# Attention of a fused block on one core: maxima of the next pair at the head of each pair, one projection per side, and crossing, copies and maxima row by DMA

## The chip, the cores and the metric

One core of one Trainium2 chip runs the whole kernel. The metric is the device time of one execution in microseconds. TensorE (PE), its weight loads (PEld), VectorE (DVE), ScalarE (ACT), GpSimd (POOL) and the queue of SyncE (SP), which issues the plain DMAs, work side by side and wait for each other through semaphores.

## What is computed

The input is 16 sequences of 512 rows of 256. With `xn` the layer-normed input, the output is `x + attention(xn) + experts(xn)`. The attention has 16 heads of 64 and low-rank projections; the experts are eight two-layer networks, to each of which an equal share of the rows is assigned by a greedy choice.

```python
h = layernorm(xn) * ln_scale + ln_bias
c_q, c_kv = h @ w_down_q.T, h @ w_down_kv.T            # 128 wide each
q, k, v = (c_q @ w_up_q.T, c_kv @ w_up_k.T, c_kv @ w_up_v.T)   # split into 16 heads of 64
q, k = rope(q), rope(k)    # (e, o) -> (e cos - o sin, e sin + o cos), e and o neighbours in the head
attn = softmax(q k^T / 8)
out = attn v @ w_out.T + xn
```

## The kernel before

Three stages follow each other: layer norm with the expert scores, attention, experts. The change lies in the attention stage and in the rounding of its weights in the first. The attention stage goes through 16 sequences (`b`), two to a turn of a loop (`each_pair`: even and odd), and in each through 8 pairs of heads (`p`, with `g = 8 b + p` counted through). The work of a pair is spread over three pairs in time.

- Two pairs ahead: **projection and rotation**. `project` (L471 and below) makes q and k of pair `p + 2` in the one PSUM bank `xb`, with three matmuls (`mm3`, L436 to L438: high and low parts in fp32r). Each side is made twice, `qA` and `qB` (`kA`, `kB`), the second with weights whose neighbouring columns are swapped. `rotate` (L878, DVE) multiplies them by the cosine and by the signed sine table; `sum_q` and `sum_k` (POOL, L998, L1005) add the two products into `qr` and `kr`.
- One pair ahead: **rounding, rests and maxima**. `rounded` and `rounded_k` (ACT, L661 to L670) write the fp32r parts of `qr` and `kr` into `qC`, `kA` and `kB`; a head's 64 rows of q stand twice in `qC`, and those of k stand in `kA` and `kB`. `k_rest` (DVE, L861) and `q_rest` (DVE L866, POOL L991) write the remainders. `maxima(g, p, j)` (PE L496, j = 0 to 3) multiplies q and k into the bank pair `mb`, and `reduce` (DVE L870) takes the row maxima, negated, into `mx`. `mb` is one buffer, so each maxima group waits for the reduction of the one before. `maxima_rows` (PE L501) transposes `mx`, and `row_maxima` (DVE L884) spreads the 8 rows with the mask `own` into 8 rows of `qD`.
- The pair itself: **scores, exponentials, products**. `scores(b, g, p, kt)` (PE L513, L514; kt = 0 to 3) takes the ring of two bank pairs; the second matmul has the negated maxima as extra rows. `exps` (ACT L678) reads the ring. `times_v` (PE L524) accumulates into `po`. `add_half` (POOL L1012) adds the probabilities of two kt, and `denominators` (PE L534) sums them over the partitions into `xb`.
- One pair later: `den_rows`, `reciprocals`, `normalise` (DVE L893 to L906). After pair 7, `out_pair` (PE L557) makes the output, and DVE adds it to the residual (L954); SP stores it (L422). Then `values` (PE) and the ACT copies L688 make V of the next sequence.

**The order** on each engine is written out by hand in a `body` per engine. On PE a pair is: scores 0, scores 1, maxima 0, qA, maxima 1, scores 2, qB, maxima 2, scores 3, kA, the routing's total, maxima 3, kB, maxima_rows, (transposes of the next sequence in pair 4, its latents in pair 5), the routing's list sums, times_v 0 to 2, denominators, times_v 3. `xb` is shared by projections, denominators and the routing's sums, in the order of `x_order`, one after the other.

**The routing** (the assignment of rows to experts) is woven into DVE's order: a first part at the head of a pair (`route_first`), a total summed by PE (`total`, L544) and taken by DVE (`take_total`), and a second part at its end (`route_second`). It runs in 14 of the 16 pairs of a turn, not in the last two, and nearly not in the last two sequences.

SP only loads and stores the rows of a sequence.

Of the kernel before, what the change touches and what calls it, by code (L numbers as in the profile page):

```python
# [14 lines left out]
P = 128  # L15
S = 512
# [19 lines left out]
def layer_norm_stage(nc, t, a, B):  # L36
# [8 lines left out]
    with ExitStack() as c:  # L45
# [3 lines left out]
        for n in (*(f"{w}{k}" for w in ("x_loaded", "stored") for k in range(4)), "stats_ready", "aggr_ready", "rows_ready", "z_ready", "base_ready",  # L49
# [16 lines left out]
               (("wq", [P, 2, H * DH]), ("wk", [P, 2, H * DH]), ("wv", [P, H * DH]), ("wd", [P, KD, 2, L]))}  # L66
# [5 lines left out]
            (t["cos"][:], a["cos"]), (t["sin"][:], a["sin"]), (t["own"][:], a["own_tile"]),  # L72
# [179 lines left out]
def attention_stage(nc, t, a, B):  # L252
# [18 lines left out]
    with ExitStack() as c:  # L271
# [6 lines left out]
        wq, wk, wv, wd, wo, cos, sin, own, gb = [t[n] for n in ("wq", "wk", "wv", "wd", "wo", "cos", "sin", "own", "gb")]  # L278
# [5 lines left out]
        rot = sb("rot", [P, 4, S])  # L284
# [7 lines left out]
        mx = sb("mx", [P, MROWS])  # L292
        probs = sb("probs", [P, 2, TQ, 2, S])
# [30 lines left out]
        mt_full, m_rows = sem("mt_full"), sem("m_rows")  # L324
# [3 lines left out]
        hi_ready, kb_ready = sem("hi_ready"), sem("kb_ready")  # L328
# [12 lines left out]
        PV0, O0, OUT0, STORED0 = 2, 1, 1, 16  # L341
# [16 lines left out]
        def x_order(kind):  # L358

            order = []  # L360
            for p in range(PAIRS):
                ahead = p + 2 < PAIRS or kind != "odd_last"
                order += [(w, p + 2) for w in ("qA", "qB", "kA")] if ahead else []
                order += [("total", p)] if kind in TOTALS and TOTALS[kind] + p < SUMS else []
                order += [("kB", p + 2)] if ahead else []
# [14 lines left out]
        def x_uses(i, odd, last):  # L380

            before = 8 + (X_EVEN + X_ODD) * i + ((X_EVEN_LAST if last else X_EVEN) if odd else 0)
            return before, ("odd" if odd else "even") + ("_last" if last else "")
# [15 lines left out]
        WHAT = {"qA": (wq, 0, 0), "qB": (wq, 1, 0), "kA": (wk, 0, 1), "kB": (wk, 1, 1)}  # L399
# [4 lines left out]
        def _(sp):  # L404
            def load_z(b):
                sp.dma_start(zr[:], t["rows_by_seq"][b][:, :, 0:D]).then_inc(z_loaded, 16)

            def body(i, odd, last_two):
                b, last = 2 * i + odd, last_two and odd == 1
                if not last:  # L410

                    sp.wait_ge(res_stored, 16 * b + STORED0)
                    sp.sem_inc(reload, 1)
                    load_z(b + 1)

                    sp.wait_ge(ring_full, ring_at(b, "z") + 1)
                else:
                    sp.wait_ge(res_stored, 16 * b + STORED0)
                sp.sem_inc(reload, 1)
                sp.dma_start(zr[:], t["rows_by_seq"][b][:, :, D:2 * D]).then_inc(res_loaded, 16)  # L420
# [5 lines left out]
            sp.sem_inc(res_stored, STORED0)  # L426
            each_pair(sp, body)
# [3 lines left out]
        def _(pe):  # L431
# [39 lines left out]
            def project(n, what, p, seq):  # L471
# [3 lines left out]
                if p % PAIRS == 0 and what == "qA":  # L475
                    pe.wait_ge(clo_ready, seq + 1)
                    pe.wait_ge(chi_ready, seq + 1)
                w, swap, which = WHAT[what]
# [4 lines left out]
            def maxima(g, p, j, b=None):  # L483
# [4 lines left out]
                if j == 0 and p:  # L488
                    pe.wait_ge(m_rows, g)
# [989 lines left out]
```

## Time and profile before

| | us |
|---|---|
| median of 3 runs | 3395.17 |
| lowest, highest | 3388.63, 3403.9 |
| the profiled execution | 3401.81 |
| its span, first to last instruction | 3400.0 |
| PE busy | 2886.4 (85%) |
| DVE busy | 2308.9 (68%) |
| POOL busy | 1518.0 (45%) |
| ACT busy | 1463.6 (43%) |

Busy times are unions over the span. Matmuls overlap in the pipeline and their ends are modelled. The granted clock is TensorE's, 1.00 for 2.4 GHz and 0.50 for 1.2 GHz. A row of the order of time has the start, the duration, the engine, the line and in brackets how long the engine had been idle and who released it.

### The profile page before, as it was taken

To read this page: it belongs to the slowest core of one execution; us is meant where nothing else is said; L and a number is where in the kernel's file an instruction comes from. 1 tells how busy PE (TensorE), PEld (TensorE's weight loads), DVE (VectorE), ACT (ScalarE), POOL (GpSimd) and SP (SyncE) were. 2 spreads that over 40 slices of the span, in tenths; PEclk is the share of its full clock that TensorE was granted. 3 is DMA by queue.
4 is the path that set the end of the run, shared out by engine and by line. 5 is a ranking of instruction groups with operands and counts; after the bars stand their busy time and mean duration, and the time that the engine had idled before them with its cause. 6 is when DMAs were issued, how large, how long until landed. Compare 5 with 4: busy or idle time off the path is not lost. (4 is left out here: it accounts for less than half of the span.)

```text
span 3400.0 us, 40779 instructions
## 1 busy us (share of the span) xinstructions
PE 2886.4 (85%) x12466; PEld 1801.7 (53%) x12466; DVE 2308.9 (68%) x3526; ACT 1463.6 (43%) x1959; POOL 1518.0 (45%) x945
## 2 busy tenths in 40 slices
PE   4578888888888888888888888888888998598887
PEld 1244545454545454545454545454545454477777
DVE  4468686868686858685868586868686757265665
ACT  3445454535454545454535354545444544122322
POOL 2135353435353535343535343535343757444543
PEclk8789999999999999999999999999999999799999
DMA  6300000000000000000000000000000000323231
GB/s 229 136 1 7 13 7 14 7 13 7 14 7 13 7 14 7 13 7 14 7 13 7 14 7 13 7 14 7 13 7 13 7 13 1 96 83 108 82 109 38
DMA packets 77829, 100.81 MB, mean 30 GB/s; under 512 B 16689, under 2 KB 60593, under 8 KB 77361
## 3 DMA queue, kind: packets, MB, share of 16 engines
q1 hardware_dynamic: 67248, 72.97, 6.6%
q0 software_dynamic: 10368, 25.21, 2.3%
q8 instruction: 109, 1.79, 0.2%
q14 instruction: 104, 0.84, 0.1%
HBM read 64.57 MB, written 33.59 MB: 29 GB/s over the span
## 5 line engine op out<-in xcount | busy, mean ns | idle before, releaser
L1012 POOL TENSOR_TENSOR at_halves<-at_probs 128x1024 f32<-128x1024 f32 x256 | 608.4, 2377 | 546.6 <-ACT at_probs L678 393.6
L678 ACT ACTIVATE at_probs<-at_ring 128x1024 f32<-128x1024 f32 x512 | 511.8, 1023 | 645.1 <-PE at_ring L514 645.1
L870 DVE TENSOR_REDUCE at_mx<-at_maxima 128x2 f32<-128x1024 f32 x512 | 618.8, 1209 | 110.8 <-PE at_maxima L496 110.6
L524 PE MATMUL at_out<-at_probs,at_V 128*64 128x512 f32 x2048 | 507.3, 618 | 0.0
L496 PE MATMUL at_maxima<-at_kA,at_qC 128*128 128x512 f32 x1024 | 374.7, 448 | 155.8 <-DVE at_mx L870 127.8
L513 PE MATMUL at_ring<-at_qC,at_kA 128*128 128x512 f32 x1024 | 430.3, 420 | 0.8 <-ACT at_V L688 0.3
L514 PE MATMUL at_ring<-at_qD,at_kB 72*128 72x512 f32 x1024 | 414.1, 404 | 0.0
L991 POOL TENSOR_TENSOR at_qD<-at_qr,at_qC 64x512 fp32r<-64x512 f32 x128 | 184.6, 1442 | 461.6 <-ACT at_kA L665 461.4
L861 DVE TENSOR_TENSOR at_kA<-at_kr,at_kA 64x512 fp32r<-64x512 f32 x256 | 193.1, 754 | 245.4 <-ACT at_kA L665 227.2
L496 PEld LDWEIGHTS at_maxima<-at_kA,at_qC 128*128 128x128 f32 x1024 | 171.4, 198 | 294.4 <-DVE at_mx L870 165.3
L998 POOL TENSOR_TENSOR at_qr<-at_rot 128x512 f32<-128x512 f32 x128 | 164.2, 1283 | 285.7 <-DVE at_rot L878 285.7
L513 PEld LDWEIGHTS at_ring<-at_qC,at_kA 128*128 128x128 f32 x1024 | 201.0, 196 | 146.2 <-issue 96.8
L524 PEld LDWEIGHTS at_out<-at_probs,at_V 128*64 128x64 f32 x2048 | 139.8, 141 | 250.6 <-issue 233.5
L665 ACT CAST at_kA<-at_kr 64x512 fp32r<-64x512 f32 x256 | 157.9, 617 | 264.8 <-POOL at_kr L1005 262.8
L1253 PE MATMUL ff_ps_o<-ff_w,ff_hh 128*128 128x256 f32 x1536 | 210.3, 288 | 39.8 <-DVE ff_hh L1331 39.8
L534 PE MATMUL at_mixed<-at_halves,ones 128*64 128x512 f32 x1024 | 241.6, 592 | 0.0
L688 ACT COPY at_V<-at_ring 128x1024 f32<-128x1024 f32 x64 | 64.9, 1014 | 388.7 <-PE at_ring L438 388.7
L1253 PEld LDWEIGHTS ff_ps_o<-ff_w,ff_hh 128*128 128x128 f32 x1536 | 201.8, 192 | 55.8 <-DVE ff_hh L1331 48.0
L557 PE MATMUL at_maxima<-at_wo,at_oT 128*128 128x256 f32 x1024 | 225.3, 381 | 0.0
L514 PEld LDWEIGHTS at_ring<-at_qD,at_kB 72*128 72x128 f32 x1024 | 200.3, 196 | 41.1
L878 DVE TENSOR_TENSOR at_rot<-at_mixed,at_cos 128x512 f32<-128x512 f32 x256 | 177.0, 691 | 55.7 <-PE at_mixed L438 50.1
L557 PEld LDWEIGHTS at_maxima<-at_wo,at_oT 128*128 128x128 f32 x1024 | 193.2, 190 | 38.6 <-issue 13.0
(165 smaller groups left out, 4836.2 us busy)
## 6 DMA issues: line engine op xcount, KB each, us to landing
rows_scratch<-ln_zb SPq DMA_DIRECT2D x16, 1024.0 KB, 8.6
at_zr<-rows_scratch SPq DMA_DIRECT2D x32, 512.0 KB, 3.4
ff_raw<-in_w SPq DMA_DIRECT2D x16, 1024.0 KB, 8.2
ln_x<-in_x SPq DMA_DIRECT2D x16, 512.0 KB, 3.4
rows_scratch<-at_zr SPq DMA_DIRECT2D x16, 512.0 KB, 3.1
raw_wq<-in_wq SPq DMA_DIRECT2D x1, 1024.0 KB
raw_wk<-in_wk SPq DMA_DIRECT2D x1, 1024.0 KB
at_wo<-in_woT SPq DMA_DIRECT2D x1, 1024.0 KB
```

What stands on the lines that cost most here:

```text
L496: last = T.matmul(mb[:, i], qC[:, par, head, q * P:(q + 1) * P], kA[:, par, head], start=True, stop=True)
L513: T.matmul(slot[:, head], kA[:, par, head, keys], qC[:, par, head], start=True, stop=False)
L514: last = T.matmul(slot[:, head], kB[0:DH + MROWS, par, head, keys], qD[0:DH + MROWS, par, head], start=False, stop=True)
L524: last = T.matmul(po[head * DH:(head + 1) * DH], V[:, kt, h * DH:(h + 1) * DH], probs[:, p % 2, kt, head], start=(kt == 0), stop=(kt == TQ ...
L534: last = T.matmul(xb[head * DH:(head + 1) * DH], t["ones"][:, 0:DH], halves[:, half, head], start=(half == 0), stop=(half == 1))
L557: last = T.matmul(mb[:, q // 2, (q % 2) * D:(q % 2 + 1) * D], oT[:, p, q * P:(q + 1) * P], wo[:, p], start=(p == 0 and q % 2 == 0), stop=( ...
L678: A.activation(probs[:, p % 2, kt], ring[ring_local(b, "S", p, kt) % 2][:], ACT.Exp, scale=SCALE).then_inc(ring_read, 1)
L861: V_.tensor_tensor(kA[o, par, head], kr[s], kA[s, par, head].bitcast(F32), ALU.subtract).then_inc(alo_ready, 1)
L870: V_.tensor_reduce(mx[:, 2 * j:2 * j + 2], mb[:], AX.X, ALU.max, negate=True).then_inc(m_read, 1)
L991: G.tensor_tensor(qD[0:DH, p % 2, 0], qr[0:DH], qC[0:DH, p % 2, 0].bitcast(F32), ALU.subtract).then_inc(qlo_ready, 1)
L1012: G.tensor_tensor(halves[:, half], probs[:, p % 2, 2 * half], probs[:, p % 2, 2 * half + 1], ALU.add).then_inc(halves_added, 1)
L1253: last = T.matmul(acc(q), xx, ww, start=(f == 0 and m == 0 and q % 2 == 0), stop=(f == NF - 1 and m == 2), skip_group_check=True)
```

## The change

- **One projection a side.** `qA`, `qB` become `q`; `kA`, `kB` become `k`; the swapped weights are gone. `rotate` writes both products, cosine and sine, in one DVE operation of 128x1024 that reads `xb` twice.
- **Crossing by DMA.** Since neighbouring rows are no longer swapped by the weights, two DMAs a side on SP's queue move the odd partitions of the sine product to the even ones of `crossed` and the other way, 64 partitions of 2 KB each. `sum_q` and `sum_k` wait for them.
- **Copies by DMA.** ACT writes one copy of each head's q and k (`rounded`); SP's `stack` makes the second ones, in `qC` and `kB`.
- **Maxima row by DMA.** ACT copies the transposed maxima (`maxima_copied`), and a DMA lays the 8 rows out as one row of `qD` (`spread_maxima`). The matmul L514 has 65 rows where it had 72.
- **Order.** PE: maxima 0, q, scores 0, maxima 1, scores 1, k, maxima 2, scores 2, scores 3, (transposes, latents), maxima 3, times_v 0 to 2, maxima_rows, total, list sums, times_v 3, denominators. ACT rounds pair `p + 2` after the exponentials of pair `p`, with `maxima_copied` between the heads. POOL's `sum_k` goes ahead of the second `add_half`. DVE's `k_rest` of head 0 is made at the end of the pair before, for `p + 2`. SP has an order of its own for all this.

```diff
         def _(sp):
+            def cross(n, what, g):
+                w, done, summed = (0, q_crossed, qr_ready) if what == "q" else (1, k_crossed, kr_ready)
+                sp.wait_ge(x_read, n + 1)
...
+                sp.dma_start(crossed[0::2, w], rot[1::2, w, 1]).then_inc(done, 16)
+                sp.dma_start(crossed[1::2, w], rot[0::2, w, 1]).then_inc(done, 16)
+            def stack(g, p, head):
...
+                sp.wait_ge(hi_ready, 2 * g + head + 1)
+                sp.dma_start(qC[o, par, head].bitcast(F32), qC[s, par, head].bitcast(F32)).then_inc(q_stacked[head], 16)
+                sp.dma_start(kB[0:DH, par, head].bitcast(F32), kA[s, par, head].bitcast(F32)).then_inc(k_stacked[head], 16)
+            def spread_maxima(g, p):
+                sp.wait_ge(m_copied, g + 1)
+                sp.dma_start(qD[DH:DH + 1, p % 2].rearrange("o h (t n) -> o (h t) n", t=TQ).bitcast(F32),
+                             mrows[:].bitcast(F32)).then_inc(m_rows, 16)
             def body(i, odd, last_two):
+                for p in range(PAIRS):
+                        stack(g + 1, p + 1, 0)
+                    spread_maxima(g, p)
+                        stack(g + 1, p + 1, 1)
+                        for what in ("q", "k"):
+                            cross(x_at(xs, (what, p + 2)), what, g + 2)
...
         def _(pe):
+                    mxs(0)
+                    proj("q")
                     scores(b, g, p, 0)
+                    mxs(1)
                     scores(b, g, p, 1)
-                    mxs(0)
-                    proj("qA")
-                    mxs(1)
+                    proj("k")
+                    mxs(2)
                     scores(b, g, p, 2)
-                    proj("qB")
-                    mxs(2)
                     scores(b, g, p, 3)
-                    proj("kA")
-                    if ("total", p) in X[xs[1]]:
-                        total(xs, i, p)
-                    mxs(3)
-                    proj("kB")
-                    if nxt:
-                        maxima_rows(g + 1)
...
+                    mxs(3)
+                    for kt in range(TQ - 1):
+                        times_v(b, g, p, kt)
+                    if nxt:
+                        maxima_rows(g + 1)
+                    if ("total", p) in X[xs[1]]:
+                        total(xs, i, p)
...
+                    times_v(b, g, p, TQ - 1)
                     denominators(b, xs, g, p)
-                    times_v(b, g, p, TQ - 1)
...
         def _(act):
                     exps(b, g, p, 3)
+                    if after:
+                        rounded(g + 2, p + 2, 0, ring_at(b, "S", p, TQ - 1) + 1)
+                    if nxt:
+                        maxima_copied(g + 1)
+                    if after:
+                        rounded(g + 2, p + 2, 1, None)
...
         def _(dve):
                     if nxt:
-                        k_rest(g + 1, p + 1, 0)
                         k_rest(g + 1, p + 1, 1)
                         q_rest(g + 1, p + 1)
                     if p:
                         den_rows(xs, g - 1, p - 1)
                     red(0)
-                    turn("qA")
+                    turn("q")
+                    red(1)
                     if p:
                         reciprocals(xs, g - 1, p - 1)
-                    red(1)
-                    if p:
                         normalise(b, last, g - 1, p - 1)
-                    turn("qB")
                     red(2)
-                    turn("kA")
+                    turn("k")
+                    red(3)
+                    if ahead:
+                        k_rest(g + 2, p + 2, 0)
                     if ("total", p) in X[xs[1]]:
                         take_total(xs, p)
-                    red(3)
-                    turn("kB")
-                    if nxt:
-                        row_maxima(g + 1, p + 1)
                     route_second(i, xs, last_two, PAIRS * odd + p)
...
         def _(pool):
                     add_half(b, xs, g, p, 0)
                     if ahead:
-                        sum_q(x_at(xs, ("qB", p + 2)), g + 2)
+                        sum_q(g + 2)
+                    if ahead:
+                        sum_k(g + 2)
                     add_half(b, xs, g, p, 1)
-                    if ahead:
-                        sum_k(x_at(xs, ("kB", p + 2)), g + 2)
```

## Rows read from the trace of the kernel before

**Rows 1.** The page, busy time, share of the span and instructions of each engine.

```profile
PE 2886.4 (85%) x12466; PEld 1801.7 (53%) x12466; DVE 2308.9 (68%) x3526; ACT 1463.6 (43%) x1959; POOL 1518.0 (45%) x945
```

**Rows 2.** Busy time by stretch: stage, routing pair, plain pair, first pair.

```profile
core 0: us, PE busy (x) PEld busy (x) DVE busy (x) ACT busy (x) POOL busy (x), PEclk, DMA share, GB/s
182.00:2915.00 2733.00, 2399.97 (x9737) 1404.98 (x9736) 1953.01 (x2973) 1264.84 (x1667) 1249.35 (x730) 0.97 0.03 10
...
1083.35:1101.10 17.75, 15.30 (x66) 8.33 (x64) 15.76 (x25) 8.95 (x13) 8.57 (x5) 1.00 0.00 1
1194.83:1211.36 16.53, 15.11 (x63) 8.13 (x61) 11.69 (x15) 4.42 (x5) 7.26 (x4) 1.00 0.01 2
...
1060.37:1083.35 22.98, 17.88 (x64) 10.17 (x64) 14.10 (x21) 14.56 (x21) 10.34 (x6) 0.85 0.07 24
```

**Rows 3.** Order of time, in the routing pair that starts at 1083.35.

```profile
1087.28 0.73 PE L496 MATMUL at_maxima<-at_kA,at_qC 128*128 128x512 f32 x2 [0.52 <-DVE at_mx L870]
...
1088.15 0.71 DVE L899 STREAM_TRANSPOSE at_rec<-at_rec_col 128x512 f32<-128x512 f32 x1
...
1091.59 0.40 PE L436 MATMUL at_mixed<-at_cl,at_wk 128*128 128x512 f32 x1
...
1091.83 0.39 PE L437 MATMUL at_mixed<-at_cl,at_wk 128*128 128x512 f32 x1
```

**Rows 4.** Groups by line, 300 to 2700 us: busy, mean ns | idle before.

```profile
L870 DVE TENSOR_REDUCE at_mx<-at_maxima 128x2 f32<-128x1024 f32 x449 | 542.5, 1208 | 90.1 <-PE at_maxima L496 90.0
L1012 POOL TENSOR_TENSOR at_halves<-at_probs 128x1024 f32<-128x1024 f32 x224 | 532.5, 2377 | 508.5 <-ACT at_probs L678 355.8 <-PE at_mixed L438 152.5
...
L861 DVE TENSOR_TENSOR at_kA<-at_kr,at_kA 64x512 fp32r<-64x512 f32 x224 | 169.8, 758 | 199.6 <-ACT at_kA L665 182.5 <-DVE at_rt_cnt L765 12.5 <-DVE at_rt_cnt L787 1.6
...
L878 DVE TENSOR_TENSOR at_rot<-at_mixed,at_cos 128x512 f32<-128x512 f32 x224 | 154.9, 691 | 31.4 <-PE at_mixed L438 27.3
...
L998 POOL TENSOR_TENSOR at_qr<-at_rot 128x512 f32<-128x512 f32 x112 | 143.7, 1283 | 251.4 <-DVE at_rot L878 251.4
...
L662 ACT CAST at_qC<-at_qr 64x512 fp32r<-64x512 f32 x224 | 138.4, 618 | 2.7
...
L954 DVE TENSOR_TENSOR at_zr<-at_zr,at_maxima 128x1024 f32<-128x1024 f32 x14 | 17.1, 1222 | 173.5 <-PE at_maxima L557 173.5
```

**Rows 5.** DMA issues with size and time to landing; SP's issues in order of time.

```profile
rows_scratch<-at_zr SPq DMA_DIRECT2D x16, 512.0 KB, 3.1
...
ident<-in_ident SPq DMA_DIRECT2D x1, 64.0 KB, 1.9
...
centT<-in_centT SPq DMA_DIRECT2D x1, 8.0 KB, 1.7
...
1.19 0.42 SPq L1411 DMA_DIRECT2D before<-in_before  x1
1.66 0.42 SPq L1411 DMA_DIRECT2D ones<-in_ones  x1
```

**Rows 6.** Order of time, DVE beside POOL and the routing's ends; L763 by line.

```profile
1174.25 2.37 POOL L986 TENSOR_TENSOR at_cl<-at_h,at_cl 128x1024 fp32r<-128x1024 f32 x1 [3.51 <-ACT at_cl L651]
1174.38 2.32 DVE L818 TENSOR_TENSOR at_rt_avail<-at_rt_avail,at_rt_work 128x64 f32<-128x64 f32 x1
...
L763 DVE TENSOR_TENSOR at_rt_ge<-at_rt_v,at_rt_cand x77: 624/1699/1715, 222.8 to 2491.6; 128x448 f32<-128x448 f32 x77
...
1079.67 0.22 DVE L772 TENSOR_SCALAR_CACHE_REDUCE at_rt_flags<-at_rt_tot,at_rt_one 128x7 f32<-128x7 f32 x1
...
1082.24 0.62 DVE L765 TENSOR_REDUCE at_rt_cnt<-at_rt_ge 128x7 f32<-128x448 f32 x1
```

**Rows 7.** Busy time by stretch, columns as in rows 2: around two falls of the clock.

```profile
1067.70:1073.20 5.50, 5.46 (x13) 4.32 (x14) 2.97 (x4) 1.65 (x2) 2.67 (x2) 0.50 0.00 0
1064.00:1067.70 3.70, 1.44 (x5) 0.86 (x5) 2.47 (x4) 3.65 (x6) 1.19 (x1) 0.83 0.00 0
1124.00:1131.30 7.30, 5.37 (x23) 3.34 (x22) 6.14 (x9) 3.29 (x4) 4.26 (x3) 1.00 0.00 1
1131.30:1134.70 3.40, 3.40 (x9) 1.00 (x10) 3.07 (x8) 1.65 (x3) 2.26 (x2) 0.50 0.00 0
```

More of the change, by code:

```diff
@@ L380, in x_uses @@
         def x_uses(i, odd, last):
-            before = 8 + (X_EVEN + X_ODD) * i + ((X_EVEN_LAST if last else X_EVEN) if odd else 0)
+            before = 4 + (X_EVEN + X_ODD) * i + ((X_EVEN_LAST if last else X_EVEN) if odd else 0)
             return before, ("odd" if odd else "even") + ("_last" if last else "")
@@ L426, in _ @@
             sp.sem_inc(res_stored, STORED0)
+            for p in range(2):
+                for j, what in enumerate(("q", "k")):
+                    cross(2 * p + j, what, p)
+                if p == 0:
+                    for head in range(2):
+                        stack(0, 0, head)
             each_pair(sp, body)
@@ L651, in latent, with maxima_copied @@
                 A.copy(cl[:, 0], h32[:]).then_inc(chi_ready, 1)
+            def maxima_copied(g):
+                act.wait_ge(mt_full, g + 1)
+                if not (isinstance(g, int) and g == 0):
+                    act.wait_ge(m_rows, 16 * g)
+                A.copy(mrows[:], mb[0:MROWS, 0, 0:P]).then_inc(m_copied, 1)
             def rounded(g, p, head, ring_done):
                 par, s = p % 2, slice(head * DH, (head + 1) * DH)
-                o = slice((1 - head) * DH, (2 - head) * DH)
                 if head == 0:
@@ L661, in rounded @@
                 A.copy(qC[s, par, head], qr[s])
-                A.copy(qC[o, par, head], qr[s])
                 if head == 0:
@@ L665, in rounded @@
                 A.copy(kA[s, par, head], kr[s]).then_inc(hi_ready, 1)
-            def rounded_k(p):
-                par = p % 2
-                for head in range(2):
-                    last = A.copy(kB[0:DH, par, head], kr[head * DH:(head + 1) * DH])
-                last.then_inc(kb_ready, 1)
             def exps(b, g, p, kt):
@@ L691, in body @@
                     nxt = not last or p + 1 < PAIRS
-                    done = ring_at(b, "V") if p == 0 else ring_at(b, "S", p - 1, TQ - 1) + 1
-                    if nxt:
-                        rounded(g + 1, p + 1, 0, done)
-                        rounded(g + 1, p + 1, 1, None)
-                        rounded_k(p + 1)
+                    after = not last or p + 2 < PAIRS
                     exps(b, g, p, 0)
```

150 lines of the change are left out of this document (82 added, 68 removed).

## The prediction

> **What bounds the kernel now.** I began with the page's busy shares [rows 1]: TensorE is busy for 85% of the 3400.0 us, VectorE for 68%. Of the attention stage, 182 to 2915 us, PE is busy for 2400 of 2733 us at a mean granted clock of 0.97 [rows 2]. The stage is 16 sequences of 8 pairs, about 170 us each. The busy time by stretch [rows 2] also shows three kinds of pair. One that carries routing work is 17.75 us long with PE busy for 15.30 and DVE for 15.76, so it is bound by neither alone. One without routing takes 16.53 us (PE 15.11, DVE 11.69). The first pair of a sequence takes 22.98 us, of which PE works only 17.88. 84 pairs after the first carry routing (7 in each of 7 even sequences, 5 in each of 7 odd ones), 28 don't, and 16 are first ones.
>
> The order of time [rows 3] shows where a pair loses PE time: a reduction of the maxima ends at 1087.23 and the next maxima matmul starts at 1087.28, with PE idle for 0.52 us. So the front of a pair goes in step with DVE, and its back (the products with V, the denominators) runs on PE alone while DVE, POOL and ACT get ready the next pair. Matmuls of 512 columns follow each other every 0.235 us at full clock [rows 3]; the busy means of 0.4 us overlap.
>
> **The change, part by part.** Durations are from [rows 3, 4].
>
> Single projections take away 6 matmuls a pair: 6 x 0.235 = 1.4 us of PE. DVE's four rotations of 0.69 us become two of 1024 elements a partition out of PSUM. The nearest row is L954 with the same shape, 1.22 us, so 2.76 becomes 2.44. The spreading of the maxima (L884, another DVE operation of 1024 elements a partition) becomes a copy of 8x128 on ACT, under the 0.62 us of an ACT copy of 64x512, and a DMA. ACT loses four copies of 0.62 us (2.5 us a pair); ACT was not the limit. In all PE has about 12.9 us of work in a pair, DVE some 12 without routing and 15 with it.
>
> What is added is a chain. Two DMAs cross the sine product of k, and only when both have landed can POOL add. No row shows a DMA from SBUF to SBUF. The nearest [rows 5]: 64 KB lands 1.9 us after its issue, 512 KB to HBM after 3.1, so by a line between them 128 KB takes about 2.1; issues follow each other every 0.47 us on the SP queue. With SP's waits (0.15) and the hand-over to POOL (0.1) a crossing costs 0.15 + 0.47 + 2.1 + 0.1 = 2.8 us. The bounds are 2.4 (1.7 for landing, the smallest loads) and 3.8 (3.1). Before, the same place was a hand-over of 0.2 us.
>
> By the Trainium skill (DMA: Bandwidth & Descriptors, Anatomy of one DMA) a DMA costs about 2.0 us and its bytes at 436 GB/s, an estimate of 2.3 for 128 KB, and most of the 2 us is the receipt from the target memory, HBM's being heaviest. By its sum each crossing would be 0.2 longer than mine, 20 us in all; by its remark on the target it would be shorter. No run so far shows either.
>
> Now the order matters. In the new program DVE goes through den_rows, red 0, turn q, red 1, reciprocals, normalise, red 2, turn k, red 3, k_rest(g+2, head 0), the routing's total and second part, the routing's first part of the next pair, k_rest(g+1, head 1), q_rest, and again den_rows. k_rest(g+2, head 0) is new there: it needs kA, rounded by ACT from a kr that POOL sums from the crossed product of the turn k just before. Queued behind it on DVE are take_total, the routing and all of the next pair's front; PE's denominators wait for take_total. POOL's sum_k has moved ahead of add_half 1, so the 2.38 us of this add (L1012) and the denominators wait for the crossing too.
>
> I walk one routing pair with time 0 at the start of den_rows, full clock. den_rows 0.71, red 0 to 1.93, turn q to 3.15 (its projection waits for den_rows and is there at 1.8), red 1 to 4.4, reciprocal 0.25 and transpose 0.71 to 5.4, normalise 0.68 to 6.1, red 2 to 7.3, turn k to 8.5, red 3 to 9.7. In this time PE is never late: it has mx 2 done at 5.3 and mx 3 (waiting for red 2) at 8.1. The crossing of k lands at 11.3, sum_k (1.28) ends at 12.6, ACT's kA (0.62) at 13.2. PE has ended times_v 3 at 12.0 and stands.
>
> Then comes a collision. DVE operations that read two operands from SBUF do not run beside a POOL add [rows 6]: L818, 128x64, started 0.13 us after a POOL operation and took 2.32 us, until that one ended, and L763 ranges from 0.62 alone to 1.70. k_rest is such an operation, and POOL begins add_half 1 at 12.6, 0.6 us ahead of it, until 15.0. So k_rest ends at 15.5, the total is read at 15.7, PE's denominators run 15.7 to 17.4. The routing's two parts take from 1079.67 to 1082.86, that is 3.2 us, of which L763's wait beside POOL is 1.1 [rows 6]; POOL's q_rest (1.28) now stands at the same place, so 2.5 to 3.2: I take 2.4 after the total is read, as q_rest has run in part, to 18.1. k_rest(head 1) and q_rest, 0.69 each, to 19.5. This is where the next den_rows starts: **19.5 us a routing pair** where it was 17.75. Without routing the same walk gives 15.5 + 2 x 0.7 to 16.9, or 18.1 when POOL's q_rest goes between: 17.4 where it was 16.54.
>
> The first pair gains. Its roundings were queued on ACT behind the copies of V, which held up its maxima (the 5.1 us of idle PE in [rows 2]). Now they are made in the last pair, and it has no den_rows: about 18.3 us, and 21 where the routing begins a round (9 operations more at its end). This is hidden by the output matmuls and V's projections; if SP, which waits for the output before it stacks, lands later than these 6 us, a stall of 1 to 2 us returns.
>
> Sum against the profiled run (3401.8 us; the median of the runs is 3395.2, 6.6 less): 77 routing pairs in the places p = 1 to 6, 77 x 1.75 = +135. 19 others there, 19 x 0.9 = +17. Last pairs end at the denominators, not at den_rows: -6. First pairs: 9 x -4.7 and 7 x -2.7 = -61. Latents and transposes now lie in PE's waits (1.3 us a sequence): -20. Half the wq and wk to round and fewer steps ahead of the first sequence: -9. Total **+56 at full clock: 3458**.
>
> **The clock** decides the rest. PE now stands from 12.0 to 15.7 and from 17.9 to 20.3, with only the denominators and one maxima group between: busy for 2.2 us out of 8.3. In [rows 7] PE was busy 1.44 of 3.7 us and then ran at half clock, 1.2 GHz, for the next 5.5 us; it was busy 5.37 of 7.3 and then ran 3.4 us at half. So I expect a fall in nearly each pair. At half clock the front of a pair follows PE, not DVE: the projection of q is 0.4 late, S 0 (4 matmuls x 0.43) and mx 1 then end at 4.9 and not at 3.2. So red 1 starts 1.5 to 1.7 late, and up to 2.2 if the clock is back only after mx 2; I take 1.7. 112 pairs x 1.7 = 190; I count it for three pairs out of four, 143. So 3458 + 143 = 3601, against the median 3594: **3590**.
>
> **Rivals.**
> 1. Loop as above, clock mostly kept: 3450. For it: the gap of 3.7 us is cut by other work in pairs with latents, and one busy stretch may do. Against it: the second case of [rows 7], which fell with PE busy for 74%.
> 2. The other side, faster: the crossing costs little and PE is the bound again. The point from which this decides is the slack in the walk: the loop must be 1.8 us shorter than 19.5, so the crossing at or under 1.0 us, or DVE's head start on POOL such that the add of 2.38 us doesn't lie between kr and k_rest. Then the PE saving shows: 112 x about 0.9 = 100 less, first pairs 61 less: 3240. Against it: no DMA row lands in under 1.7 us.
> 3. Transfers queue on each other: nine DMAs a pair, and the crossing of k behind stacks or the 512 KB stores; each at 3.8 us adds 1.0 x 96 to the forecast: 3690 and above. Against it: 1 MB in 20 us is 50 GB/s, and one store of 512 KB in 3.1 us [rows 5] is 165.
>
> **How the numbers follow.** Forecast 0.55, rival 1 0.22, rival 2 0.15, rival 3 0.08. The range holds the forecast with the half clock from none to 2.2 us and rival 1 with a landing of 1.7 us (3450 - 38), up to rival 3 in part: 3410 to 3700. About 0.5% (17 us) is what a measurement of this kernel can tell from no change. Faster 0.16, within 0.07, slower 0.77: the first is rival 2, the middle is the low end of rival 1.
>
> **What the profile would show.** Right: DVE idle for 3 to 5 us a pair ahead of k_rest, released by ACT's kA; PE idle ahead of the denominators; k_rest over 1.5 us long; routing pairs above 19 us; crossings 2 to 2.5 us from issue to landing; mean clock in the attention stage under 0.9 where it was 0.97; first pairs shorter. Wrong: crossings under 1.5 us, k_rest at 0.7 us, PE busy above 90% in the pairs, or a clock still at 0.97.

## The result and the profile after

| | before | after |
|---|---|---|
| median, us | 3393.28 | 3625.54 (3615.36 to 3632.84, 4 runs) |
| ratio of the times | | 1.068 (95% interval 1.064 to 1.071) |
| profiled execution, its span | 3401.81, 3400.0 | 3615.36, 3613.6 |
| bytes moved by DMA, MB | 100.81 | 234.74 |

The changed kernel is 6.8% slower. The forecast was 3590, the range 3410 to 3700. The busy times of the page of after, to be read beside [rows 1]: TensorE has 768 matmuls fewer, and its busy share is down to 79%, so it stands idle for more of the time.

```profile
PE 2863.3 (79%) x11698; PEld 1732.0 (48%) x11698; DVE 2314.6 (64%) x3142; ACT 1165.3 (32%) x1575; POOL 1525.7 (42%) x945
```

The busy time by stretch of after, beside [rows 2] (stage; two routing pairs; the denominators of the second of them). The granted clock of the stage fell from 0.97 to 0.88, and to 0.50 in the last stretch.

```profile
182.00:3130.00 2948.00, 2383.09 (x8974) 1337.19 (x8973) 1959.76 (x2590) 968.56 (x1286) 1256.72 (x729) 0.88 0.20 54
...
1115.10:1134.44 19.34, 15.95 (x62) 8.25 (x61) 12.94 (x18) 7.96 (x11) 8.86 (x5) 0.91 0.35 99
1134.44:1153.70 19.26, 15.43 (x58) 7.27 (x56) 15.00 (x22) 6.54 (x9) 8.85 (x5) 0.85 0.20 55
1149.93:1153.70 3.77, 3.77 (x9) 0.93 (x9) 3.36 (x9) 0.00 (x0) 0.79 (x1) 0.50 0.32 72
```

**One pair of after.** The second of these pairs, in order of time. Its `den_rows` starts at 1134.44, the next one's at 1153.70.

```profile
1142.89 0.47 SPq L419 DMA_DIRECT2D at_crossed<-at_rot  x1
1143.40 0.59 SPq L420 DMA_DIRECT2D at_crossed<-at_rot  x1
1145.49 1.27 POOL L1047 TENSOR_TENSOR at_kr<-at_rot,at_crossed 128x512 f32<-128x512 f32 x1 [2.15 <-DMA at_crossed<-at_rot]
1146.72 2.34 POOL L1054 TENSOR_TENSOR at_halves<-at_probs 128x1024 f32<-128x1024 f32 x1
1146.79 0.62 ACT L721 CAST at_kA<-at_kr 64x512 fp32r<-64x512 f32 x1 [2.80 <-POOL at_kr L1047]
1147.44 2.16 DVE L916 TENSOR_TENSOR at_kA<-at_kr,at_kA 64x512 fp32r<-64x512 f32 x1 [3.60 <-ACT at_kA L721]
1149.63 0.17 DVE L787 COPY at_rt_tot<-at_mixed 128x7 f32<-128x7 f32 x1
...
1149.93 3.68 PE L587 MATMUL at_mixed<-at_halves,ones 128*64 128x512 f32 x8 [3.50 <-DVE at_rt_tot L787]
...
1153.54 1.22 PE L548 MATMUL at_maxima<-at_kA,at_qC 128*128 128x512 f32 x2
1153.70 0.71 DVE L940 STREAM_TRANSPOSE at_rec<-at_mixed 128x512 f32<-128x512 f32 x1
```

One chain runs through it: turn k (ends 1142.71), the two DMAs, `sum_k`, ACT's kA, `k_rest`, the routing's total, the denominators. DVE waits 3.60 us inside it and PE 3.50. The groups by line, 300 to 2700 us as in [rows 4], show it repeated: DVE idle 333 us ahead of `k_rest`, where [rows 4] had 182, and `k_rest` itself at a mean of 1542 ns where it had 758.

```profile
L916 DVE TENSOR_TENSOR at_kA<-at_kr,at_kA 64x512 fp32r<-64x512 f32 x208 | 320.8, 1542 | 356.4 <-ACT at_kA L721 333.2 <-DVE at_rt_cnt L820 17.3 <-DVE at_rt_work L798 1.7
```

**Where the 213.6 us of span lie.** Each sequence ends with DVE's addition of its output to the residual (L954 before, L997 after). These are the first, the 14th, 15th and 16th of after; before, the first stood at 367.37 and the last at 2913.57.

```profile
374.24 1.22 DVE L997 TENSOR_TENSOR at_zr<-at_zr,at_maxima 128x1024 f32<-128x1024 f32 x1 [11.53 <-PE at_maxima L610]
...
2762.10 1.22 DVE L997 TENSOR_TENSOR at_zr<-at_zr,at_maxima 128x1024 f32<-128x1024 f32 x1 [11.53 <-PE at_maxima L610]
...
2962.65 1.22 DVE L997 TENSOR_TENSOR at_zr<-at_zr,at_maxima 128x1024 f32<-128x1024 f32 x1 [13.33 <-PE at_maxima L610]
...
3128.94 1.22 DVE L997 TENSOR_TENSOR at_zr<-at_zr,at_maxima 128x1024 f32<-128x1024 f32 x1 [11.52 <-PE at_maxima L610]
```

By the distances of these additions the first ends 6.9 us later; the 13 sequences behind it grew by 153.9, that is 11.8 each; the 15th grew by 38.5 (162.1 to 200.6), the last by 15.9 (150.3 to 166.3), and what follows them lost 1.8. The last two sequences do almost no routing search but issue its 64 indirect scatters. The order of time there shows a crossing that took over ten microseconds:

```profile
2805.05 0.96 POOL L1062 DMA_INDIRECT order_scratch<-token_ids,at_rt_ge  x1 [0.30 <-issue]
...
2806.13 0.59 SPq L420 DMA_DIRECT2D at_crossed<-at_rot  x1
...
2820.44 1.26 POOL L1041 TENSOR_TENSOR at_qr<-at_rot,at_crossed 128x512 f32<-128x512 f32 x1 [10.49 <-DMA at_crossed<-at_rot]
...
2825.27 1.97 PE L587 MATMUL at_mixed<-at_halves,ones 128*64 128x512 f32 x4 [10.18 <-POOL at_halves L1054]
```

### The profile page after: what moved, and what is told of

Its sections match the earlier page's. It is cut to its first block and busy times, and to the rows that moved or that the text cites. A ratio compares the mean times of both kernels' runs of the same rounds, so it can differ in the third digit from the quotient of the medians.

```text
span 3613.6 us, 41744 instructions
## 1 busy us (share of the span) xinstructions
PE 2863.3 (79%) x11698; PEld 1732.0 (48%) x11698; DVE 2314.6 (64%) x3142; ACT 1165.3 (32%) x1575; POOL 1525.7 (42%) x945
## 2 busy tenths in 40 slices
DMA packets 161807, 234.74 MB, mean 65 GB/s; under 512 B 34080, under 2 KB 79008, under 8 KB 161568
## 5 line engine op out<-in xcount | busy, mean ns | idle before, releaser
L916 DVE TENSOR_TENSOR at_kA<-at_kr,at_kA 64x512 fp32r<-64x512 f32 x256 | 390.9, 1527 | 488.8 <-ACT at_kA L721 463.4
L587 PE MATMUL at_mixed<-at_halves,ones 128*64 128x512 f32 x1024 | 376.6, 865 | 370.2 <-DVE at_rt_tot L787 261.3
L567 PE MATMUL at_ring<-at_qD,at_kB 65*128 65x512 f32 x1024 | 431.6, 421 | 0.0
L548 PE MATMUL at_maxima<-at_kA,at_qC 128*128 128x512 f32 x1024 | 395.1, 470 | 24.7 <-DMA at_qC<-at_qC 16.0
L587 PEld LDWEIGHTS at_mixed<-at_halves,ones 128*64 128x64 f32 x1024 | 83.5, 178 | 596.7 <-POOL at_halves L1054 470.6
L932 DVE TENSOR_TENSOR at_rot<-at_mixed,at_turns 128x1024 f32<-128x1024 f32 x256 | 312.1, 1219 | 49.5 <-PE at_mixed L489 45.7
L548 PEld LDWEIGHTS at_maxima<-at_kA,at_qC 128*128 128x128 f32 x1024 | 192.4, 215 | 264.1 <-issue 173.8
L1047 POOL TENSOR_TENSOR at_kr<-at_rot,at_crossed 128x512 f32<-128x512 f32 x128 | 162.0, 1266 | 254.3 <-DMA at_crossed<-at_rot 254.3
L567 PEld LDWEIGHTS at_ring<-at_qD,at_kB 65*128 65x128 f32 x1024 | 211.5, 207 | 51.3
L718 ACT CAST at_qC<-at_qr 64x512 fp32r<-64x512 f32 x256 | 157.9, 617 | 172.8 <-POOL at_qr L1041 169.7
```

Source lines behind the costliest of these rows:

```text
L548: last = T.matmul(mb[:, i], qC[:, par, head, q * P:(q + 1) * P], kA[:, par, head], start=True, stop=True)
L567: last = T.matmul(slot[:, head], kB[0:DH + 1, par, head, keys], qD[0:DH + 1, par, head], start=False, stop=True)
L587: last = T.matmul(xb[head * DH:(head + 1) * DH], t["ones"][:, 0:DH], halves[:, half, head], start=(half == 0), stop=(half == 1))
L916: V_.tensor_tensor(kA[o, par, head], kr[s], kA[s, par, head].bitcast(F32), ALU.subtract).then_inc(alo_ready, 1)
L932: V_.tensor_tensor(rot[:, 0 if what == "q" else 1], xb[:].unsqueeze(1).broadcast_to([P, 2, S]), turns[:], ALU.mult).then_inc(x_read, 1)
```

## The experiments

My theory after this reading: the chain turn k, crossing, `sum_k`, kA, `k_rest`, total, denominators sets the pair; its price is the crossing and the collision of `k_rest` with POOL's add. The rival: the lost time is TensorE's lower clock. Each kernel is the changed one with the edit shown, unless another is named. The kernel before took 3393 to 3404 us beside them (medians; its single executions lay between 3385 and 3409). `both_orders` and `q_stack_early` are medians of 10 executions and `q_early_filled` of 4; the others were executed once, so a difference of under some 20 us says nothing.

### The collision on POOL

```diff
 # POOL
+                    add_half(b, xs, g, p, 1)
                     sum_k(...)
-                    add_half(b, xs, g, p, 1)
```

> Starts from the changed kernel (3625 us, routing pair 19.3 us from one den_rows to the next); POOL's second add_half goes back ahead of sum_k. Theory (VectorE's loop runs through the crossing of k, POOL's sum and ACT's rounding, and k_rest then also waits for a POOL add of 2.4 us): k_rest of head 0 falls from 2.2 us to 0.7, the add is done at 11.4 us after den_rows, sum_k starts no later than before; routing pair 18.0 us, 1.3 less, total about 3490 to 3510. Rival half clock (PE's slow stretches are the cost): the wait ahead of the denominators stays in routing pairs, since they wait for the total; little change, 3600 or more. Rival transfers (the nine DMAs themselves): no change.

Measured: **3457.3**, 168 less. With the add out of the way `k_rest` has its bare cost (by line, 300 to 2700 us):

```profile
L916 DVE TENSOR_TENSOR at_kA<-at_kr,at_kA 64x512 fp32r<-64x512 f32 x222 | 156.8, 706 | 417.5 <-ACT at_kA L721 394.2 <-DVE at_rt_cnt L820 17.3 <-DVE at_rt_work L798 1.7
```

The gain is above the 115 to 135 us that I expected. The collision alone would reach it, by an estimate from the after trace: 1.46 us (2.16 less 0.70) at `k_rest` in 112 pairs are 164. The mean granted clock rose as well, from 0.884 to 0.901, and this run does not take the two apart. VectorE still waits 394 us for kA: the crossing is still there.

The Trainium skill (SBUF — State Buffer, Who interferes with whom) says that a VectorE instruction with two SBUF inputs contends with a GpSimd instruction that reads SBUF, and that the order of issue decides which of the two blocks. The trace agrees: `k_rest` took 2.16 us and ended 0.54 us behind the POOL add that was running (until 1149.06), and takes 0.706 without one.

### The crossing of k

```diff
 # SP, in cross()
+                if what == "k":
+                    sp.sem_inc(done, 32)
+                    return
 # POOL
-                G.tensor_tensor(kr[:], rot[:, 1, 0], crossed[:, 1], ALU.add).then_inc(kr_ready, 1)
+                G.tensor_tensor(kr[:], rot[:, 1, 0], rot[:, 1, 1], ALU.add).then_inc(kr_ready, 1)
```

> Changed kernel (3625 us), in which POOL's sum for k adds the two products of the same row as they are, and SP signals in place of the two DMAs; k is left uncrossed, so the rotation of k is not the reference's. The DMAs of q stay. Theory: VectorE's loop loses the 2.8 us of the crossing and keeps 0.3; sum_k ends at 10.3 (behind sum_q) instead of 12.6: routing pair 17.0 us instead of 19.3, total 3390 to 3440. Rival orders alone (with the POOL and VectorE order as it is, the crossing is hidden anyway): over 3550.

This kernel leaves the crossing of k out, so its k is not rotated as it should be and its output is wrong; it serves as a measure of time.

Measured: **3382.3**, 243 less than the changed kernel and just under the 3390 that I had as the lower end. That is 2.2 us in each of 112 pairs, somewhat less than the crossing's 2.8, of which the hand-over remains. DVE's wait for kA is down from 333 to 172.3 us; `k_rest` still collides, at 1435 ns (by line, 300 to 2700 us):

```profile
L919 DVE TENSOR_TENSOR at_kA<-at_kr,at_kA 64x512 fp32r<-64x512 f32 x227 | 325.7, 1435 | 196.3 <-ACT at_kA L724 172.3 <-DVE at_rt_cnt L823 17.3 <-DVE at_rt_work L801 1.7
```

So even without the crossing of k the rest of the change, as it is ordered here, gains next to nothing: 3382, where the kernel before took 3401 beside it.

### Taking the total out of the chain

If PE's wait for the total is the link that matters, reading it before `k_rest` should help.

```diff
 # DVE
-                    if ahead:
-                        k_rest(g + 2, p + 2, 0)
                     take_total(...)
+                    if ahead:
+                        k_rest(g + 2, p + 2, 0)
```

> Changed kernel with take_total on VectorE ahead of k_rest(g+2, head 0). Theory: the denominators no longer wait for the total, but still for the second add_half (15.0 us), and VectorE itself goes on as late as before: pairs 0 to 0.3 us shorter, total 3590 to 3625. Rival half clock: the PE wait falls from 3.5 us to 2.2 or less with half of the denominators between, the clock falls more rarely, 50 us or more less: under 3575. Rival transfers: no change.

Measured: **3686.5**, 61 slower than the changed kernel, outside both expectations. The denominators now run early and at full clock, and PE's idle time has moved to just ahead of the next pair's front. In order of time:

```profile
1158.68 0.50 PE L487 MATMUL at_mixed<-at_cl,at_wq 128*128 128x512 f32 x1 [3.62 <-DVE at_rec L940]
1159.58 0.63 PE L566 MATMUL at_ring<-at_qC,at_kA 128*128 128x512 f32 x1
...
1161.29 1.05 PE L548 MATMUL at_maxima<-at_kA,at_qC 128*128 128x512 f32 x2
...
1162.38 1.23 DVE L925 TENSOR_REDUCE at_mx<-at_maxima 128x2 f32<-128x1024 f32 x1 [1.25 <-PE at_maxima L548]
```

Matmuls follow each other every 0.43 us, the granted clock's lower level of 1.2 GHz, and DVE now waits 1.25 us for maxima 1. In the changed kernel's own pair the same reduction did not wait.

This wait can be counted. Pairs 1 to 7 of the first 13 sequences are 91 pairs; I call a front slow when the reduction of its maxima 1 waits 0.9 us or more. The kernel before has no slow front, the changed kernel has 31, and this one has 77. My theory had no term for where the idle time lies. The new one: PE's stall costs the clock in either place, but on the denominators DVE has other work, and on the front DVE, which sets the pace, waits for it.

### The clock, filled at two places

The same kernel with 14 matmuls of no use in that gap, between maxima 0 and the projection of q:

```diff
+                    if p:
+                        free = ring_slot(...)      # the slot that scores 0 overwrites
+                        for j in range(14):
+                            T.matmul(free[:, 0], qC[:, p % 2, 0, 0:P], kA[:, p % 2, 0], start=True, stop=True)
```

> The kernel with the total taken first (3687 us, 61 more than the changed kernel), with 14 matmuls of 512 columns more in every pair but a sequence's first, between maxima 0 and the projection of q, into a ring slot that scores 0 writes over; they fill TensorE's wait of 3.6 us ahead of the front. Theory formed after the first four runs (the half-clock stretch follows TensorE's longest gap; here it lay on scores 0 and maxima 1, which VectorE waits for, in the changed kernel on the denominators, which are waited for by nothing): the front runs at full clock, red 1 no longer waits 1.25 us, total 3600 or less in spite of 190 us more of matmuls. Rival (the clock is not what made it slower than the changed kernel): 3687 or more, as the added work is 3.3 us a pair.

Measured: **3581.6**, 105 less than without the filler, with 3.3 us more matmul work a pair (14 x 0.235); mean granted clock 0.943, and 5 slow fronts of 91 in place of 77. The clock does cost time at the front. Then the changed kernel with 12 such matmuls in its own gap, ahead of the denominators:

```diff
+                    if nxt:
+                        for j in range(12):
+                            T.matmul(mb[:, 1], qC[:, (p + 1) % 2, 0, 0:P], kA[:, (p + 1) % 2, 0], start=True, stop=True)
                     denominators(...)
```

> The changed kernel with 12 matmuls of no use put where TensorE waits in each pair, between the last product with the values and the denominators (3.5 us idle in the changed kernel's pair, ended by the copy of the total behind k_rest). Their results are overwritten. Theory (the half clock in the changed kernel falls on the denominators, 3.3 to 3.7 us for eight in place of 1.7 to 1.9, and on two matmuls of the maxima behind them, and that costs the loop): the denominators fall below 2.2 us, the mean granted clock rises from 0.88 to 0.93 or more, and the pairs lose 1 to 1.8 us each: 3400 to 3520. Rival (the denominators at half clock are mostly hidden, since what sets the next pair's start is the crossing, k_rest and the query's own chain): the clock rises but the time moves by less than 60 us, 3560 to 3640.

Measured: **3642.4**, within 60 us of the changed kernel as the rival had it, though 2 us above its range. The clock rose from 0.884 to 0.933 and the denominators' mean fell by 29%, and the time did not fall. By line, 182 to 3130 us, after first:

```profile
L587 PE MATMUL at_mixed<-at_halves,ones 128*64 128x512 f32 x1024 | 376.6, 865 | 370.2 <-DVE at_rt_tot L787 261.3 <-POOL at_halves L1054 102.6 <-DVE at_rt_work L849 6.1
```

and with the filler:

```profile
L587 PE MATMUL at_mixed<-at_halves,ones 128*64 128x512 f32 x1016 | 253.8, 617 | 89.5 <-POOL at_halves L1057 51.8 <-DVE at_rt_tot L790 37.5 <-DVE at_rt_work L852 0.2
```

The whole time alone does not prove that half clock is free on the denominators, for the filler also moved the half clock: this kernel has 50 slow fronts where the changed one has 31. Single pairs decide it. By stretch, two routing pairs of this kernel, the first at full clock throughout, the second with a slow front; and that front in order of time:

```profile
1722.39:1741.74 19.35, 16.79 (x69) 9.30 (x69) 15.09 (x23) 6.54 (x9) 8.93 (x5) 1.00 0.20 56
1164.25:1185.14 20.89, 18.31 (x69) 10.44 (x69) 15.08 (x23) 6.54 (x9) 8.95 (x5) 0.92 0.18 51
...
1168.95 1.22 DVE L928 TENSOR_REDUCE at_mx<-at_maxima 128x2 f32<-128x1024 f32 x1 [1.25 <-PE at_maxima L548]
```

The pair at full clock takes 19.35 us; the changed kernel's at 1134.44, with its denominators at half clock, took 19.26. So half clock on the denominators costs nothing. The pair with a slow front takes 1.5 us more.

### Putting k_rest back

```diff
 # DVE: head 0 made behind the next pair's routing again
+                        k_rest(g + 1, p + 1, 0)
                     ...
-                    if ahead:
-                        k_rest(g + 2, p + 2, 0)
```

> Changed kernel with k_rest of head 0 where it was before the change, behind the routing's first part of the next pair; POOL's order stays as changed. Theory: the routing's two parts (1.9 to 3.2 us) run while VectorE would wait for the crossing; what is left is the collision with POOL's add of 2.4 us, now met by the routing's 128x448 comparison or by k_rest: routing pair 17.6 to 18.3 us, total 3460 to 3540. Rival half clock: the denominators start at 15.0 as soon as the add is done, gap of 3 us, so 3575 or more. Rival transfers: no change.

Measured: **3685.6**, 60 slower, where I expected 85 to 165 faster. The wait ahead of `k_rest` is gone (21.7 us in all), but maxima 0 of the next pair needs both rests, and they are now made just ahead of it. The collision with POOL's add has not gone either: it now meets the routing's comparison (L818), which takes 1277 ns where it took 625. By line, 300 to 2700 us:

```profile
L818 DVE TENSOR_TENSOR at_rt_ge<-at_rt_v,at_rt_cand 128x448 f32<-128x448 f32 x72 | 91.9, 1277 | 2.5
...
L548 PE MATMUL at_maxima<-at_kA,at_qC 128*128 128x512 f32 x814 | 332.9, 496 | 180.9 <-DVE at_kA L916 161.5 <-DMA at_qC<-at_qC 17.6 <-DVE at_mx L925 1.2
```

Again PE's idle time stands right ahead of the front, and its first matmuls run at half clock (in order of time):

```profile
1153.64 1.22 PE L548 MATMUL at_maxima<-at_kA,at_qC 128*128 128x512 f32 x2 [2.28 <-DVE at_kA L916]
...
1155.51 0.80 PE L487 MATMUL at_mixed<-at_cl,at_wq 128*128 128x512 f32 x1 [0.66 <-DVE at_rec L940]
```

The two matmuls of maxima 0 take 1.22 us, where 0.73 is usual; 83 of the 91 fronts are slow. Now both edits together:

```diff
 # POOL
+                    add_half(b, xs, g, p, 1)
                     sum_k(...)
-                    add_half(b, xs, g, p, 1)
 # DVE
+                        k_rest(g + 1, p + 1, 0)
                     ...
-                        k_rest(g + 2, p + 2, 0)
```

> Changed kernel with both: second add_half ahead of sum_k on POOL, k_rest of head 0 behind the routing. Projections, crossings, copies and maxima row by DMA stay as changed. Theory: routing pair 16.7 us, plain pair about 16.7, first pairs short as in the changed kernel: total 3360 to 3440, about level with the kernel before (3393). The clock recovers with it (0.93 or more in the attention stage), as PE's gap ahead of the denominators is gone. Rival transfers (the nine DMAs cost the time): stays above 3550.

Measured: **3411.7**, ratio to before 1.004 (1.002 to 1.006). So these two orders give back 214 of the 232 us, though the second one alone costs 60. The time is inside the expectation; the clock is not (0.891, I had asked for 0.93 or more), and 81 of the 91 fronts are still slow. So slow fronts are not what parts this kernel from `krest_back` (274 us). The edit between them is POOL's order alone, and with it the comparison L818 is back at 624 ns and PE's wait for the add, ahead of the denominators, falls from 147 to 4 us. What is late next is the second copy of q: PE waits 155.2 us in total for it ahead of maxima 0. From the waits, 300 to 2700 us:

```profile
PE at_maxima L548 <- DMA at_qC<-at_qC: 155.2, 71, 12.1
```

SP issued the copies of q and k only when both were rounded, so q's waited for k's chain. The next kernel gives q a signal of its own:

```diff
 # SP, in stack()
-                sp.wait_ge(hi_ready, 2 * g + head + 1)
+                sp.wait_ge(q_rounded, 2 * g + head + 1)
                 ...                                      # the copy within qC
+                sp.wait_ge(hi_ready, 2 * g + head + 1)
 # ACT
-                A.copy(qC[s, par, head], qr[s])
+                A.copy(qC[s, par, head], qr[s]).then_inc(q_rounded, 1)
```

> Both orders restored (3412 us), and SP issues the second copy of q as soon as ACT has rounded q, a signal of its own, not with that of k. Theory: maxima 0 of a pair waited 1.97 us for this DMA; now it waits for k_rest alone, 1.2 us earlier. VectorE's loop is not on it, so by itself 0 to 0.3 us a pair: 3370 to 3412. If the clock gets back sooner with it, less.

Measured: **3392.0**, ratio 0.998 (0.996 to 1.000): no change against before, and 20 us under `both_orders`, inside the expectation. PE's wait mostly changed its name, to `k_rest` (153.9 us ahead of maxima 0); the clock stayed at 0.893 and 81 fronts slow.

### Filling the gap as well

The same kernel with 5 matmuls of no use ahead of maxima 0 and 6 behind it, in all pairs but the first of a sequence.

```diff
+                    if p:
+                        for j in range(5):
+                            T.matmul(mb[:, 1], qC[:, p % 2, 0, 0:P], kA[:, p % 2, 0], start=True, stop=True)
                     maxima(...)
+                    if p:
+                        for j in range(6):
+                            T.matmul(free[:, 0], qC[:, p % 2, 0, 0:P], kA[:, p % 2, 0], start=True, stop=True)
```

> The same with 5 matmuls ahead of maxima 0 and 6 behind it in every pair but a first, 2.6 us of TensorE's wait of 3.5 us filled. Theory: the front of a pair runs at full clock, red 1 starts 1.2 to 1.7 us earlier, on 112 pairs: 3200 to 3290, under the kernel before (3393). Rival (the clock costs nothing, VectorE's order does): 3400 or more.

Measured: **3245.5**, ratio to before 0.956 (0.952 to 0.959), 146 less than without the filler. The clock is 0.961, and no front of the 91 is slow. In order of time:

```profile
1023.77 1.42 PE L637 MATMUL at_maxima<-at_kA,at_qC 128*128 128x512 f32 x5
...
1025.84 1.54 PE L643 MATMUL at_ring<-at_kA,at_qC 128*128 128x512 f32 x6
1027.02 1.18 DVE L936 TENSOR_REDUCE at_mx<-at_maxima 128x2 f32<-128x1024 f32 x1
...
1028.88 0.63 PE L551 MATMUL at_maxima<-at_kA,at_qC 128*128 128x512 f32 x2
...
1029.55 1.22 DVE L936 TENSOR_REDUCE at_mx<-at_maxima 128x2 f32<-128x1024 f32 x1
```

The front's matmuls follow each other every 0.235 us, and the reduction of maxima 1 waits for nothing. Routing pairs without transposes or latents are 16.3 us long, where before had 17.75. This kernel beats both.

### The scatters

```diff
 # POOL
-                    if last_two:
-                        k = PAIRS * odd + p
-                        scatter_order(...)               # some four a pair
             each_pair(pool, body)
+            scatter_order(range(NT))                     # all 64 behind the last pair
```

> The changed kernel with one edit: the 64 indirect scatters of the routing, which POOL issues some four per pair in the last two sequences, are all issued behind the last pair. In the changed kernel the 14th sequence after the first is 200.6 us and the last 166.3, 38.5 and 15.9 us longer than before; the 13 others grew by 11.8 us on average, and a crossing beside scatters took about 10 us in place of 2.8. Theory (crossing and scatters share the DMA engines): without scatters the 14th sequence falls to about the 187 us of the other even-numbered ones or below it (177 to 189), the last loses a few us, no wait of POOL for a crossing is longer than some 4 us; but the 64 scatters of 1.0 to 1.3 us now stand in a row ahead of what reads the order, so up to some 64 to 80 us come behind the last pair, less what the output projections hide of it: total 3600 to 3670, with the two sequences together 20 to 40 us shorter. Rival (those sequences are long for what POOL issues, not for what the queues carry, or for some other work of the last two sequences): the 14th stays above 195, or the waits for the crossing stay near 10 us.

Measured: **3652.1**. The 15th sequence (the 14th after the first) is 161.5 us, below what I had expected, and the last 151.8, where the changed kernel has 200.6 and 166.3 and the kernel before 162.1 and 150.3. No wait of POOL for a crossing is over 4 us between 2500 and 3110 us, where after has eight, of up to 10.5. In these two sequences POOL waits 79 us for crossings in the changed kernel and 30 here. So the crossing is slow beside the scatters, and the two sequences are 54 us shorter without them; my 20 to 40 was too low. The edit also takes the issuing of the scatters away from POOL in these pairs, so the few us that the waits leave over may be that. The other half of the trade is there as well: the attention ends 37.6 us earlier (3091.35), and what follows takes 74.3 more, for the scatters now stand in a row. Why a plain DMA is slow beside them (shared engines, or their order in the queues) was not taken apart.

## Why the forecast was right, and where not

The sign, the chain and the size of a routing pair were right; of the sum, three terms were not.

- **The routing pair.** The walk gave 19.5 us from `den_rows` to `den_rows`; the trace has 19.26 and 19.34. Its points, counted from 1134.44, by walk and by trace: `sum_k` starts 11.3 and 11.05; `k_rest` ends 15.5 and 15.16; the total is read by 15.7 and 15.36; next `den_rows` 19.5 and 19.26. The last agrees although the denominators took 3.68 us in place of 1.7: DVE's routing work covers them, as the pair of `filled_wait` at full clock shows (19.35 us). The crossing, from the end of turn k to the start of `sum_k`, took 2.78 us against 2.8, and `no_k_crossing` shows that it lies on the path.
- **The price of a DMA.** By a line between two loads, 128 KB should land in 2.1 us. The copies of 128 KB landed in 2.2 and 2.4 (the two lines of DMA issues below). The Trainium skill (DMA: Bandwidth & Descriptors, Anatomy of one DMA) gives, for DMAs that GpSimd issues, 2.0 us and the bytes at 436 GB/s, an estimate of 2.3. The prediction used it for DMAs of SP's queue without saying so; the trace agrees with the sum there too. The section's remark on the target memory can't be weighed here, as the transfers to HBM are also larger.

```profile
at_qC<-at_qC SPq DMA_DIRECT2D x256, 128.0 KB, 2.2
at_kB<-at_kA SPq DMA_DIRECT2D x256, 128.0 KB, 2.4
```

- **First failed term: the clock, +143.** I put the half clock on the front of a pair, 1.7 us in three pairs of four. The clock fell as forecast, to 0.89 between 300 and 2700 us. But in the usual routing pair it fell on the denominators (the stretches shown first: 0.50 from 1149.93 to 1153.70) and was back for the front, and there it costs nothing. Only 31 of the 91 fronts are slow, one pair in three. A slow front costs about 1.9 us here (pair 1 of an even sequence mostly takes 21.2 to 21.3 us with one and 19.38 without), so by an estimate 59 us in all. The mechanism I had named is real, as `total_first` (+61) and the two fillers at the front (-105, -146) show; it met fewer pairs.
- **Second failed term: the other pairs.** At full clock I had +56 for the whole kernel; the 13 middle sequences alone grew by 153.9, which leaves some 95 without the slow fronts. From one `den_rows` to the next, summed over 13 sequences, pairs 1 to 3 grew by 74 us, pair 4 (transposes) by 38, pair 5 (latents) by 23, pair 6 by 52 and pair 7 by 34; the way from pair 7 into the next sequence shrank by 64. Pairs 1 to 3 are 1.9 us each, near my 1.75. The latents were to vanish in PE's waits (-20 with the transposes). They stand ahead of maxima 3, on the path of DVE, which waits 2.66 us for them; that pair is 22.1 us long. Pair 6 I had not walked by itself: its front is slow in all 13 sequences. PE stands for 4.63 us ahead of it, while DVE's `k_rest` and `q_rest` (2.36 and 1.75 us) run beside POOL's rest of the latents (L1029). Where pair 6 is a plain one, as at 1239.43, it takes 18.94 us, above both of my cases (16.9 and 18.1): both of DVE's `k_rest` collide there, 3.86 us for the two, and the slow front adds waits of 0.61 and 1.06 us. In order of time:

```profile
1227.59 0.63 PE L548 MATMUL at_maxima<-at_kA,at_qC 128*128 128x512 f32 x2
...
1228.26 1.23 DVE L925 TENSOR_REDUCE at_mx<-at_maxima 128x2 f32<-128x1024 f32 x1 [2.66 <-PE at_maxima L548]
...
1234.94 2.35 POOL L1029 TENSOR_TENSOR at_cl<-at_h,at_cl 128x1024 fp32r<-128x1024 f32 x1 [2.97 <-ACT at_cl L702]
1235.47 2.36 DVE L916 TENSOR_TENSOR at_kA<-at_kr,at_kA 64x512 fp32r<-64x512 f32 x1
...
1240.19 0.69 PE L487 MATMUL at_mixed<-at_cl,at_wq 128*128 128x512 f32 x1 [4.63 <-DVE at_rec L940]
...
1241.86 1.22 DVE L932 TENSOR_TENSOR at_rot<-at_mixed,at_turns 128x1024 f32<-128x1024 f32 x1 [0.61 <-PE at_mixed L489]
...
1244.14 1.22 DVE L925 TENSOR_REDUCE at_mx<-at_maxima 128x2 f32<-128x1024 f32 x1 [1.06 <-PE at_maxima L548]
...
1253.98 3.86 DVE L916 TENSOR_TENSOR at_kA<-at_kr,at_kA 64x512 fp32r<-64x512 f32 x2 [3.59 <-ACT at_kA L721]
```

- **Third failed term: the last two sequences.** My sum treated them like the others. The scatters, there before as well, now run beside a transfer on the path: +38.5 and +15.9. Rival 3 had transfers that queue on each other, but stacks and stores, and throughout; the trace has the slow crossings only beside the scatters (from 300 us to there POOL waits 3.13 us at most for a crossing).
- **What held:** the first pairs gain. From the last `den_rows` of a sequence to the second pair's of the next it took 44 to 47 us before, and 38 to 45 after, 4.9 less on average. Rival 2, a crossing at or under 1.0 us, is what `no_k_crossing` comes near to; it gave 3382 and not 3240, since the collision and PE's stall remain.

One number of the prediction does not follow from its rows: PE's work of about 12.9 us in a pair. 15.30 less 1.4 is 13.9, and the pair of `filled_wait` at full clock has 16.79 less the filler's 3.02, 13.8. The sum does not use it.

That 3590 came close to 3625 was in part luck: the clock term was too large (143, where an estimate gives 59), the other pairs and the last two sequences were too small, and the two nearly met. The repaired kernel shows what is to be had once neither the chain nor the clock takes it back: 148 us. How much of this the kernel before would gain from a filler of its own, at its clock of 0.97, was not tried.

How much of pair 4, of pair 7 and of the slow fronts elsewhere goes back to which wait stays open. So does a full account of why the two orders do not add up (-168 and +60 alone, -214 together): the moved collision with POOL's add and PE's wait for it are seen in `krest_back`, but were not tried apart.

## What to carry to other kernels

Where a hand-over becomes a DMA, the price is not its latency but what stands in order behind the instruction that waits for it: here a crossing of 2.8 us held up an add on POOL, the add a VectorE operation, that one a copy, and the copy eight matmuls. Walk one turn of the loop engine by engine, each kind of turn by itself, and look for the turns in which another queue uses the same DMA engines. TensorE's idle time costs a second time, in clock, where it lies right ahead of the matmuls that the pacing engine waits for; when it can't be removed, move it ahead of work that is covered, or fill it, and before reordering to remove one wait, ask where the gap goes.

## What the runs showed of the hardware

- Matmuls of no use made a kernel 4.3% faster (3392.0 to 3245.5): 11 a pair in seven pairs of eight, 2.6 us of PE each, raised the mean granted clock from 0.893 to 0.961.
- Half clock on covered work was free: a routing pair with eight of its matmuls at half clock took 19.26 us, one at full clock throughout 19.35.
- A filler ahead of covered work raised the mean clock (0.884 to 0.933) and gave nothing, and the half clock moved to other places: slow fronts rose from 31 to 50 of 91.
- A plain DMA of 128 KB within SBUF, 2.2 to 2.4 us from issue to landing, took up to some 14 us (issued by 2806.13, its reader released at 2820.44) when POOL's indirect scatters were under way, though these move 0.04 MB in the 560 us around (2570 to 3130).
